# Last attention steps of a fused transformer kernel: the back feed-forward stage begins under the middle one's outer products, and the fourth value product of the item steps goes to another buffer

### What is the reference?

```python
x = x + layernorm(L0_attn(layernorm(x)))   # causal attention over 512 rows, 16 heads of 8
x = x + layernorm(L0_ffn(layernorm(x)))    # 8 experts, top 2 by gate, hidden size 512
x = x + layernorm(L1_attn(layernorm(x)))   # attention over the 16 sequences, 16 heads of 8
x = x + layernorm(L1_ffn(layernorm(x)))

# L1_attn, for each of the 512 positions: 16 queries by 16 keys
logits = einsum('hbsd,hbtd->hbst', q, k) / sqrt(8)
gates = sigmoid(logits)
pos = cumsum(gates from the last key back)          # a fractional position per key
logits += interpolate(q @ pos_emb, pos)             # done as a sum of 16 "kinks": max(pos, n) * height
out = (softmax(logits) @ v) @ Wo + bo

# L1_ffn
s = x @ Win + bin                                   # 128 -> 64
h = relu(s[..., None] * W1 + b1)                    # 64 -> 64 x 16
out = einsum('btmh,mh->btm', h, W2) @ Wout + bout   # folded into 8 outer products of 128 x 128
```

### What was edited?

Five parts:

- The slots of the stages. Before, each stage was one run of eleven slots (turn, inner, eight outers, turn back). Now the turn, the inner product and the result have slots of their own. MIDDLE is turned at 12 and BACK at 18, while MIDDLE's outer products run in slots 15 to 22; these turns go through the bank of the kink heights, FRONT's still through the inner bank. The copy of the outer result goes to `o_t` instead of `rows_t`.
- ScalarE and VectorE take the stages' ends at other places: BACK's scale at slot 5 instead of 6 of the next step, its add behind the fourth value product instead of the second; FRONT's statistics behind the fourth logits and its add behind the kink of n = 3; MIDDLE's statistics behind that of n = 6 instead of 9.
- The slots of the kink heights, and of one expert item (slot 4 to 5).
- In the item steps the four value products are written to `prod`, `late`, `hidden2` and `late`, where it was `hidden2`, `prod`, `late` and `hidden2`. The fourth now waits for the second transposed sum; it waited for the first, and the next logits for the third semaphore value.
- The statistics of the late keys (steps 0 to 11) stand ahead of the addition of the mixture instead of behind it.

```diff
-TURN_AT = {FRONT: 2, MIDDLE: 17, BACK: 28}
-SUMS_AT, KINKS_AT, MIX_AT, PROJECT_AT = 3, (2, 4, 5, 7), (4, 5, 6, 8), 10
-ATTEND_SLOTS = [0, 1, 2, 4, 6] + list(range(9, 28))
-MIDDLE_STATS_AFTER = 9
+TURN_AT = {FRONT: 3, MIDDLE: 12, BACK: 18, LAST: 17}
+INNER_AT = {FRONT: 4, MIDDLE: 14, BACK: 23, LAST: 18}
+RESULT_AT = {FRONT: 13, MIDDLE: 24, BACK: 33, LAST: 28}
+SUMS_AT, KINKS_AT, MIX_AT, PROJECT_AT = 3, (2, 4, 6, 9), (4, 5, 6, 8), 10
+ATTEND_SLOTS = [0, 1, 2, 5, 6] + list(range(9, 28))
+FRONT_ADD_AFTER, MIDDLE_STATS_AFTER = 3, 6
...
-        three_buffers = [spare, prod[:, :, :], by_key(late[:, :, :]), spare]
+        three_buffers = [prod[:, :, :], by_key(late[:, :, :]), spare, by_key(late[:, :, :])]
...
-        z_t = rows_t
+        z_t = o_t
...
+        def turn_bank(at):
+            return inner_bank if at == FRONT else k_bank
...
-        def pe_last_stage(pe, g, k):
-            if k == 0:
-                pe_turn_last(pe, g)
-            if k == 1:
+        def pe_last_stage(pe, i, g, at, k):
+            if k == TURN_AT[at]:
+                pe_turn_last(pe, i, g, at)
+            if k == INNER_AT[at]:
                 pe_inner(pe, g)
-            if 2 <= k < 2 + K2:
-                pe_outer(pe, g, k - 2)
-            if k == 2 + K2:
+            if INNER_AT[at] < k <= INNER_AT[at] + K2:
+                pe_outer(pe, g, k - INNER_AT[at] - 1)
+            if k == RESULT_AT[at]:
                 pe_turn_result(pe, g)
...
             if j == 3 and i <= LAST_EXPERT_STEP:
-                dve.wait_ge(s_vsum, 4 * (i - 1) + 2)
+                dve.wait_ge(s_vsum, 4 * (i - 1) + 3)
...
                 v_values(dve, own_q, i, 1)
-                if BACK in stages_before:
-                    v_last_add(dve, stages_before[BACK])
...
                 v_values(dve, own_q, i, 3)
-                if i <= LAST_EXPERT_STEP:
-                    dve.wait_ge(s_vsum, 4 * (i - 1) + 3)
+                if BACK in stages_before:
+                    v_last_add(dve, stages_before[BACK])
...
+            if attend:
+                v_logits(dve, own_m, i, 3)
             if FRONT in stages:
                 v_last_stats(dve, own_q, stages[FRONT])
-            if attend:
-                v_logits(dve, own_m, i, 3)
+            if step.late_keys is not None:
...
+                v_keys_stats(dve, step.late_keys)
             if finish:
                 v_mixed_add(dve, own_q, i)
...
-            if FRONT in stages:
-                v_last_add(dve, stages[FRONT])
-            if step.late_keys is not None:
...
-                v_keys_stats(dve, step.late_keys)
...
                     v_kink(dve, own_m, n)
+                    if FRONT in stages and n == FRONT_ADD_AFTER:
+                        v_last_add(dve, stages[FRONT])
...
-                if k == 6 and BACK in stages_before:
+                if k == 5 and BACK in stages_before:
                     a_last_rows(act, stages_before[BACK])
-                if k == 13 and FRONT in stages:
+                if k == 15 and FRONT in stages:
                     a_last_rows(act, stages[FRONT])
-                if k == TURN_AT[BACK] + 2 + K2 and MIDDLE in stages and attend:
+                if k == 30 and MIDDLE in stages:
                     a_last_rows(act, stages[MIDDLE])
```

More of the change, by code:

```diff
@@ L1192 @@
 LAST_EXPERT_STEP = 10
-FRONT, MIDDLE, BACK = "front", "middle", "back"
-TURN_AT = {FRONT: 2, MIDDLE: 17, BACK: 28}
-SUMS_AT, KINKS_AT, MIX_AT, PROJECT_AT = 3, (2, 4, 5, 7), (4, 5, 6, 8), 10
-ATTEND_SLOTS = [0, 1, 2, 4, 6] + list(range(9, 28))
-MIDDLE_STATS_AFTER = 9
+FRONT, MIDDLE, BACK, LAST = "front", "middle", "back", "last"
+TURN_AT = {FRONT: 3, MIDDLE: 12, BACK: 18, LAST: 17}
[4 more added lines that the diff above has]
+FRONT_ADD_AFTER, MIDDLE_STATS_AFTER = 3, 6
 STEP_SLOTS = 46
@@ L1240, in all_steps @@
             steps[-1].last_stages = {at: 3 * (i - LAST_EXPERT_STEP - 1) + n for n, at in enumerate((FRONT, MIDDLE, BACK))}
-    steps[-1].last_stages = {MIDDLE: GROUPS - 1}
+    steps[-1].last_stages = {LAST: GROUPS - 1}
     return steps
@@ L1392, in pe_project, with pe_turn_last @@
             mm.then_inc(s_m2, 1)
-        def pe_turn_last(pe, g):
+        def pe_turn_last(pe, i, g, at):
+            bank = turn_bank(at)
             pe.wait_ge(s_xn2, g + 1)
-            if g == 0:
+            if at == FRONT:
                 pe.wait_ge(m.s_relu, E * F * GROUPS)
+                if g > 0:
+                    pe.wait_ge(s_relu2, K2 * g)
             else:
-                pe.wait_ge(s_relu2, K2 * g)
+                pe.wait_ge(s_k_read, min(4 * i + 5, 4 * GROUPS + 1))
             for j in range(G):
-                mm = pe.transpose(inner_bank[:, j * P:(j + 1) * P], o[:, j, :], t.ident[:, :])
+                mm = pe.transpose(bank[:, j * P:(j + 1) * P], o[:, j, :], t.ident[:, :])
             mm.then_inc(s_turned2, 1)
@@ L1473, in pe_step @@
                 for at, g in step.last_stages.items():
-                    pe_last_stage(pe, g, k - TURN_AT[at])
+                    pe_last_stage(pe, i, g, at, k)
                 hidden_item, product_item = step.hidden_at(k), step.product_at(k)
@@ L1648, in v_step @@
                 v_mixed_stats(dve, own_q, i)
+            if attend:
+                v_logits(dve, own_m, i, 3)
             if FRONT in stages:
                 v_last_stats(dve, own_q, stages[FRONT])
-            if attend:
-                v_logits(dve, own_m, i, 3)
+            if step.late_keys is not None:
+                if step.late_keys % R > 0:
+                    dve.wait_ge(m.s_x1, group_of(step.late_keys) + 1)
+                v_keys_stats(dve, step.late_keys)
             if finish:
@@ L1656, in v_step @@
                 m.v_gates(dve, step.gates, m1, s_m1, fill_of["gates", step.gates], s_m1_read)
-            if FRONT in stages:
-                v_last_add(dve, stages[FRONT])
-            if step.late_keys is not None:
-                if step.late_keys % R > 0:
-                    dve.wait_ge(m.s_x1, group_of(step.late_keys) + 1)
-                v_keys_stats(dve, step.late_keys)
             if attend:
@@ L1673, in v_step @@
             if finish and not attend:
-                v_last_stats(dve, own_q, stages[MIDDLE])
-                v_last_add(dve, stages[MIDDLE])
+                v_last_stats(dve, own_q, stages[LAST])
+                v_last_add(dve, stages[LAST])
         def a_copy(act, dst, bank, s_fill, fill, s_read):
@@ L1713, in a_turned_rows, with a_copy_turned_rows @@
             a_scale(act, s_rstd2, 2 * g + 3, row(g), o, rstd_of[:, g, :], shift_of[:, g, :]).then_inc(s_xn2, 1)
-        def a_copy_turned_rows(act, g):
-            act.wait_ge(s_z_turned, g)
-            a_copy(act, rows_t[:, :], inner_bank[:, :], s_turned2, g + 1, s_turned2_read)
+        def a_copy_turned_rows(act, g, at):
+            act.wait_ge(s_in, g)
+            a_copy(act, rows_t[:, :], turn_bank(at)[:, :], s_turned2, g + 1, s_turned2_read)
         def a_inner(act, g, k):
@@ L1727, in a_outer @@
         def a_outer(act, g):
+            act.wait_ge(s_z_turned, g)
             await_(act, passed["scalar"], s_y2, K2 * g + K2 + 4)
@@ L1736, in a_last_rows, with a_last_stage @@
             a_scale(act, s_rstd3, g + 1, lambda j: z_bank[:, j * P:(j + 1) * P], y3[g % 2], rstd3, shift3).then_inc(s_y3, 1)
-        def a_last_stage(act, g, k):
-            if k == 0:
+        def a_last_stage(act, g, at, k):
+            if k == TURN_AT[at]:
                 a_turned_rows(act, g)
[L1742 to L1745, removed]
+            if k == TURN_AT[at] + 1:
+                a_copy_turned_rows(act, g, at)
+            if INNER_AT[at] < k <= INNER_AT[at] + K2:
+                a_inner(act, g, k - INNER_AT[at] - 1)
+            if k == INNER_AT[at] + K2 + 1:
+                a_outer(act, g)
         def a_step(act, step, before):
@@ L1786, in a_step @@
                     act.activation(pos[:, :, :, :], pos[:, :, :, :], ACT.Copy, scale=0.5, bias=0.5).then_inc(s_tanh, 1)
-                if k == 6 and BACK in stages_before:
+                if k == 5 and BACK in stages_before:
                     a_last_rows(act, stages_before[BACK])
-                if k == 13 and FRONT in stages:
+                if k == 15 and FRONT in stages:
                     a_last_rows(act, stages[FRONT])
-                if k == TURN_AT[BACK] + 2 + K2 and MIDDLE in stages and attend:
+                if k == 30 and MIDDLE in stages:
                     a_last_rows(act, stages[MIDDLE])
                 for at, g in stages.items():
-                    a_last_stage(act, g, k - TURN_AT[at])
-                    if k == TURN_AT[at] + 2 + K2:
-                        a_outer(act, g)
+                    a_last_stage(act, g, at, k)
                 if k == 15 and step.gates is not None:
@@ L1813, in a_step @@
             if finish and not attend:
-                a_last_rows(act, stages[MIDDLE])
+                a_last_rows(act, stages[LAST])
         def p_rstd(pool, mv, r, nm, s_var, s_pool, s_rstd, number):
```

(8 more changed lines are left out.)

### What does the profiler show before the change?

One profiled execution on the slowest core, in us unless ns is written; L12 is line 12 of the kernel. 1 busy time (PEld: TensorE's weight loads), 2 busy tenths in 40 slices (PEclk: granted clock), 3 DMA queues, 4 the chain that ended last, 5 costly groups with the idle time before them and its releaser, 6 DMA issues. The chain is left out here.

```text
span 2505.2 us, 37821 instructions
## 1 busy us (share of the span) xinstructions
PE 2084.1 (83%) x12597; PEld 1259.9 (50%) x12597; DVE 1781.2 (71%) x4613; ACT 1105.8 (44%) x1845; POOL 804.3 (32%) x1366
## 2 busy tenths in 40 slices
PE   3688999999999999978788998889988866667665
PEld 1123555555555555546566666666666643334233
DVE  3777666666666665510399888989889998878883
ACT  0344555555555555534333443334432335444542
POOL 3234444444444444312124244242441212110111
PEclk7688999999999999989999998999989988777777
DMA  5433333333232232001000000000000000000000
GB/s 137 115 69 86 70 69 69 69 70 69 63 66 66 56 82 53 19 1 68 1 35 35 1 35 1 34 35 1 35 1 34 1 1 5 13 13 9 4 13 13
DMA packets 87813, 101.21 MB, mean 40 GB/s; under 512 B 11065, under 2 KB 82369, under 8 KB 83521
## 3 DMA queue, kind: packets, MB, share of 16 engines
q1 hardware_dynamic: 80770, 94.42, 15.3%
q10 hardware_dynamic: 6848, 4.36, 0.6%
HBM read 68.35 MB, written 29.62 MB: 39 GB/s over the span
## 5 line engine op out<-in xcount | busy, mean ns | idle before, releaser
L783 DVE CUSTOM_DVE_ANT_0 scores<-scores,causal 128x512 f32<-128x512 f32 (+3 forms) x1024 | 475.4, 521 | 319.7 <-PE scores L643 318.5
L493 PEld LDWEIGHTS experts_bank<-w,hidden 128*128 128x128 f32 x4096 | 530.3, 195 | 185.4 <-issue 149.4
L493 PE MATMUL experts_bank<-w,hidden 128*128 128x128 f32 x4096 | 560.5, 282 | 11.4 <-ACT hidden L481 11.4
L984 POOL TENSOR_SCALAR_AFFINE_SELECT probs<-probs 128x256 f32<-128x256 f32 (+1 forms) x448 | 191.2, 440 | 539.8 <-ACT probs L898 535.7
L898 ACT ACTIVATE probs<-turned 128x1024 f32<-128x1024 f32 x320 | 326.3, 1020 | 84.8 <-PE turned L663 57.0
L475 PE MATMUL rest_bank<-xe,w 128*128 128x512 f32 x576 | 312.7, 630 | 59.1 <-ACT hidden L481 47.1
L481 ACT ACTIVATE hidden<-rest_bank 128x512 f32<-128x512 f32 x288 | 170.2, 595 | 433.7 <-issue 235.3
L464 POOL TENSOR_TENSOR xe<-xn_t,mask_all 128x512 f32<-128x512 f32 x128 | 225.5, 1770 | 158.2 <-ACT xn_t L452 89.5
L481 ACT ACTIVATE hidden<-hidden_bank 128x512 f32<-128x512 f32 x224 | 133.5, 596 | 300.8 <-PE hidden_bank L475 167.4
L475 PE MATMUL hidden_bank<-xe,w 128*128 128x512 f32 x448 | 232.7, 601 | 0.0
L675 PE MATMUL o_bank<-probs,v_ext 128*32 128x512 f32 (+3 forms) x2048 | 183.7, 455 | 1.8 <-POOL probs L984 1.8
(11 more groups left out here) (252 smaller groups left out, 2981.6 us busy)
## 6 DMA issues: line engine op xcount, KB each, us to landing
mask_all<-mask_scratch SPq DMA_DIRECT2D x32, 1024.0 KB, 4.7
stack_q<-parts_q SPq DMA_DIRECT2D x96, 128.0 KB, 2.4
stack_k<-parts_k SPq DMA_DIRECT2D x96, 128.0 KB, 2.4
q_stack<-stack_q SPq DMA_DIRECT2D x32, 384.0 KB, 5.9
k_stack<-stack_k SPq DMA_DIRECT2D x32, 384.0 KB, 9.4
x<-in_L_attn_batch_dram SPq DMA_DIRECT2D x16, 256.0 KB, 4.7
w<-in_L_ffn_W_dram ACTq DMA_DIRECT2D x16, 256.0 KB, 3.1
out_dram<-x SPq DMA_DIRECT2D x16, 256.0 KB, 2.3
```

Source lines behind the costliest of these rows:

```text
L493: mm = pe.matmul(bank[:, n * P:(n + 1) * P], m.hidden[:, q % 4, n * P:(n + 1) * P], t.w2[:, k, :], start=False, stop=(k == E * F - 1), ski ...
L783: ins = dve.tensor_tensor_reduce(scores, scores, t.causal[:, N - width:N], 1.0, LOWEST, ALU.add, ALU.max, mx[:, w % 2, e, p, qt:qt + 1])
L984: pool.affine_select(out=diagonals, in_=diagonals, compare_op=ALU.is_ge, fill=0.0, base=0, pattern=[[0, heads.stop - heads.start], [1, P]] ...
```

### How fast was the old version?

| | |
|---|---|
| time, median of 3 | 2501.8 us |
| profiled execution, its own time | 2506.96 us |
| its span in the profile | 2505.2 us |
| TensorE matmuls busy | 2084.1 us, 83% |
| VectorE busy | 1781.2 us, 71% |
| ScalarE busy | 1105.8 us, 44% |
| GpSimd busy | 804.3 us, 32% |

### What happened to the run time?

Change in run time: -2.6%.

The changed kernel takes 2437.4 us (median of four, 2433.35 to 2440.15) where the kernel before takes 2501.7 us (median of four). The ratio is 0.9742, with a 95% interval of 0.9722 to 0.9762: faster by 64 us. The profiled execution took 2439.39 us, its span is 2437.7 us.

A forecast was written before the change was run, and what follows sets the result against it. The prediction took VectorE to set the pace in steps 12 to 15 and summed 2501.8 - 48 (those four steps) - 5 (step 11, final step) - 12 (item steps) = 2437 us; it predicted 2438 us, range 2420 to 2464 us.

The forecast's parts named there:

- Who sets the pace: Steps 12 to 15: VectorE sets the pace, its work in one fixed sequence, idling only where a stage or weight sums come late.
- The 6.01 us wait of BACK's add: Last steps, VectorE: behind two more value products the add's operand is there, so the 6.01 us wait goes.
- The two waits at the head of a step: Last steps, VectorE: BACK turned under MIDDLE's outer products ends some 4 us sooner; the 2.44 and 2.70 us waits nearly go.
- FRONT's copy behind the mixture's scale: Last steps, ScalarE: FRONT's outer copy, now behind the mixture's scale, gives an estimated 1 us back.
- The 1.87 us wait: Last steps, VectorE: the wait of FRONT's statistics goes behind the fourth logits, less about 1 us given back.
- The item steps: Ten item steps: new slots and late keys' statistics fill waits, at most 2.3 us each, counted 1.2 us each, 12 us.
- the full 2.3 us a step: Item steps: most the 0.90 us and 1.39 us waits could give; counted 1.2 us, as TensorE is nearly full.
- the 0.90 us: Item steps: second transposed sum directly behind the first, so the fourth product finds its buffer free and this wait goes.
- The way to a slower kernel: Fourth item-step product waits some 3 us; ScalarE's in-order chain holds last steps: about 2515 us; slower by over 0.2%: 0.03.
- Step 11 and the final step: Step 11 and the final step together give about 5 us more.

### Why the time came out as forecast, and where the reasons did not

The time was forecast at 2438 us and measured at 2437.4 us. The main cause of the 64 us is that VectorE, which sets the pace of steps 12 to 15, no longer waits there for the end of the stage BACK: in the step shown the waits of 2.44 and 2.70 us at the head of the step and of 6.01 us ahead of BACK's add are gone, and the step fell from 81.9 to 71.1 us. Over the four steps VectorE's idle time fell from 65 to 26 us. With everything in the item steps as before, the kernel still took 2455.9 us against 2502.3 us: 46 us are the last steps' and 18.5 us the item steps'. That the total came out within 1 us is luck: the last steps with step 11 and the final step were forecast to give 53 us, and the item steps 12 us, and the two misses cancel.

- **Who sets the pace.** The claim was that VectorE does in the last steps, and that its idle time is what can be had. It held: its busy time there stayed (261.2 and 259.8 us) while the four steps became 40.7 us shorter.

- **The 6.01 us wait of BACK's add: right size, wrong reason.** The forecast said that the operand would be there because the add moved behind two more value products. With the add put back behind the second product, and nothing else, the kernel took 2434.6 us, no longer than the changed one. What ended the wait is the slot of the scale on ScalarE. Before, it stood behind the copy of the third kink heights, for which ScalarE sat 8.3 us; that kink's product stood on TensorE behind the first transposed sum, which needs VectorE's first value product. At slot 5 the scale ends at 2245.96 us, ahead of all this, and VectorE is through its second product at 2249.35 us. With the add put back and the scale one slot later the wait is 3.83 us, and steps 12 to 15 are 3.1 to 3.4 us longer each. That run shows that the slot makes a wait; that all 6.01 us came from it is read from ScalarE's order in the trace of before. The Trainium skill, "PSUM — Partial Sum Buffer", section "Engine vs sequencer instructions", says that the queues of ScalarE and VectorE are strict first in, first out; the traces agree, as ScalarE sits 8.3 us at the head of its queue while the scale's operand is ready.

- **The two waits at the head of a step, 2.44 and 2.70 us: gone, but the overlap alone is not the reason.** The forecast let BACK's turn under MIDDLE's outer products end BACK 4 us sooner and so save 5 us a step. BACK does end sooner: its outer copy on ScalarE began 5.4 us after VectorE's softmax ended (steps 12 to 14) and now begins 0.2 to 0.5 us ahead of that end. But with MIDDLE and BACK in series again the kernel took 2443.3 us, 6 us more and not 20. This is the step that failed: the forecast put the whole 5 us down to the order, and the clock had as much to do with it. In the serial run TensorE's granted clock under BACK was 1.00 in four of steps 11 to 15 and 0.72 in one. Behind a BACK at 1.00 the head of step 14 waited 0.6 us; behind the one at 0.72 the head of step 15 waited 4.7 us, nearly the 5.1 us of before. Before, BACK's 16 matmuls took 9.8 to 10.1 us in each of steps 12 to 15 (granted clock 0.68 to 0.72), where they take 7.1 us at 1.00. From the mixture's statistics to the next weight sums it is 52.8 us before, 52.9 us in series with the low clock and 48.8 us with the high one, while VectorE needs 47.6 and 48.2 us for that stretch without its waits at the end. So either the overlap or the clock takes some 4 us off the stages, and each is enough. What raised the clock is open. A second part was not forecast: on TensorE the weight sums had stood behind FRONT's turn, 2.5 us behind the start of the first kink product; now they stand ahead of that turn, and it is 0.9 us in series at the same low clock. So about 1.6 of the 2.70 us come from moving FRONT's turn by one slot; that is read from the traces, and no run moved that turn alone.

- **FRONT's copy behind the mixture's scale: forecast at 1 us, measured at 3.17 us.** It is the term of the sum that was most clearly mis-sized. The 1.87 us wait was forecast to become 1 us, and it grew. With the copy ahead of the scale in the same slot, the wait is gone and the kernel takes 2418.2 us, 19 us less. What the 1 us left out is that the root of the mixture's variance on GpSimd, which the scale waits for, takes longer now: from the mixture's statistics to its scale it is 3.9 us before (2321.39 to 2325.25) and 5.7 us after (2264.70 to 2270.39). The root's first operation took 0.24 us before, as it fell into a stretch in which VectorE waited. Now the fourth logits' product starts at once, and the same operation takes 2.07 us and ends with that product (the timeline of the changed kernel):

```profile
...
2266.03 2.26 DVE L1512 TENSOR_TENSOR prod<-q,kv 128x2048 f32<-128x2048 f32 x1
2266.31 2.07 POOL L1830 TENSOR_SCALAR shift<-mv2b 128x4 f32<-128x4 f32 x1 [21.98 <-DVE mv2b L1501]
...
```

  The price stood in the trace of before: FRONT's own root began beside the same product there, and its first operation took 2.07 us (below the mixture's):

```profile
...
2323.00 0.24 POOL L1820 TENSOR_SCALAR shift<-mv2b 128x4 f32<-128x4 f32 x1 [31.17 <-DVE mv2b L1490]
...
2326.29 2.07 POOL L1820 TENSOR_SCALAR shift<-mv 128x4 f32<-128x4 f32 x1 [1.16 <-DVE mv L1490]
...
```

- **Whether the overlap is worth anything.** With FRONT's copy first, the kernel takes 2418.2 us overlapped and 2421.1 us in series, which the runs can't tell apart; TensorE was at 1.00 under BACK in steps 11 to 15 of that serial profile. The one profile in which the series cost 4 us at the head of a step had a BACK at 0.72. So in these runs the overlap guards the head against that clock, and gives little else.

- **The item steps: 12 us forecast, 18.5 measured (20.8 in the traces).** The discount from the full 2.3 us a step to 1.2 us, for a TensorE that is nearly full, was wrong. With the late keys' statistics put back behind the mixture's add the kernel took 2451.5 us: this exchange of two pieces of VectorE's work gives 14 us, all of the 14.3 us that VectorE had waited there in ten steps. The other half of the term, the 0.90 us, was forecast as a wait of the fourth value product; its row is the first logits, which stood behind that product. It waited 16.2 us in steps 1 to 10 before and does not wait now, but little of that was gained: the fourth product now waits 3.0 us in four of the ten steps, and the add of the expert sum 14.0 us in seven where it was 6.4. With the late keys' statistics alone put back, steps 1 to 10 take 760.5 us in the trace, and with everything put back 760.0; the medians leave 4.4 us between these two runs. The new buffers gave none of it: with them put back the kernel took 2433.8 us. The slots alone were not run.

- **The way to a slower kernel** was that the fourth value product waits some 3 us for the second transposed sum, and that ScalarE's chain holds the last steps. The first waits 3.0 us in four of ten steps together; the second showed only as the 3.17 us.

- **Step 11 and the final step** were forecast to give 5 us and gave 1 (72.51 to 73.09 and 60.20 to 58.69 us): step 11 has no BACK before it; its 1.5 us wait for the weight sums went, and FRONT's statistics and the mixture's wait 2.3 us longer there.

### What carries over to other kernels?

An operand that is late on one engine is often ready long before and stands in another engine's queue behind an instruction that waits for something else: find out what the producer's engine waited for, before moving the consumer. When a reordering takes a wait away, look at what ran beside that wait on other engines: here a short GpSimd operation lost its quiet stretch and grew by 1.8 us, a wait behind it grew to 3.17 us, and exchanging two instructions of ScalarE to get around it brought 19 us more. Read the clock beside each wait before pricing an overlap: the same code waited 0.6 and 4.7 us. And swap in independent work of the same engine ahead of a wait first: it was the cheapest of the edits and gave 14 us.

### What was not expected of the hardware?

- A GpSimd operation on 128x4 numbers takes 0.24 us beside an idle VectorE and 2.07 us beside a VectorE `TENSOR_TENSOR` over 128x2048, with whose end it ends; the three that follow, beside a `TENSOR_REDUCE`, take 0.23, 1.04 and 0.20 us as ever. The Trainium skill, "SBUF — State Buffer", section "Who interferes with whom", says that a VectorE instruction with two inputs in SBUF contends with a GpSimd instruction that reads SBUF, and that the port pair they share is an exclusive lock. The trace agrees with both halves.
- TensorE's granted clock differed between steps of the same code in the same execution: BACK's outer products at 1.00 and then at 0.72 in the run with the stages in series. A group of 16 matmuls takes 7.1 us at 1.00 and 9.8 us at 0.72. What made the difference between these two steps was not found.
